# Scan decay factors in SBUF instead of PSUM, a state ring of two slots instead of three, and four PSUM banks in turn instead of two

### What is the reference?

```python
# state-space block (both layers), hidden_states = ctx, z = layernorm(x)
x = einsum('bld,ed->bel', ctx, in_proj_w)
x = silu(conv1d_causal(x, conv_w) + conv_b)                 # 4 taps, per channel
dt_low, Bm, Cm = split(einsum('bdl,ed->bel', x, x_proj_w))
dt = softplus(einsum('brl,dr->bdl', dt_low, dt_proj_w) + dt_proj_b)
A = -exp(A_log)
def step(state, (d, b, c, u)):
    dA = exp(d[..., None] * A)
    state = state * dA + (d * u)[..., None] * b[:, None, :]
    return state, einsum('bdn,bn->bd', state, c)
y = (scan(step) + D * x) * silu(z)
# feed-forward, layer 0: 8 routed experts (2 of 8 per token) and one shared, silu(h1) * h3
# feed-forward, layer 1: gelu(x Wg) * (x Wu), then Wd; Wg, Wu, Wd dequantised from 4-bit codes
x = x + tanh(g_xattn[0]) * ssm0(ctx, layernorm(x));  x = x + tanh(g_ffn[0]) * moe(layernorm(x))
x = x + tanh(g_xattn[1]) * ssm1(ctx, layernorm(x));  x = x + tanh(g_ffn[1]) * ffn(layernorm(x))
```

### What does the change do?

The decay factors dA get two SBUF tiles of their own, one for each channel half, in place of two PSUM banks. The ring of scan states hs goes from three slots to two, so that the scan of state s waits for the product hC of state s - 2 where it waited for that of s - 3. The two PSUM banks join the PB banks, so that four of them take turns: a piece waits for the reader of the fourth piece before it where it waited for that of the second.

```diff
-RBC, RU, RH, RC = 3, 2, 3, 3
+RBC, RU, RH, RC = 3, 2, 2, 3
...
+NB = 4
...
-    return {key: n % 2 for n, key in enumerate(keys)}
+    return {key: n % NB for n, key in enumerate(keys)}
...
+        dA = [sb(f"decay{n}", [P, HT]) for n in range(NJ)]
         hs = sb("hs", [P, RH, NJ, HT])
...
-        PB = [bank("PB0"), bank("PB1")]
+        PB = [bank(f"PB{n}") for n in range(NB)]
         Y = [bank("Y0"), bank("Y1")]
-        dA = [bank("dA0"), bank("dA1")]
         DN = [bank("DN0"), bank("DN1")]
...
-            reader = [None, None]
+            reader = [None] * NB
```

### Where does the old version spend its time?

The page is one execution under the profiler, slowest core; times in us unless marked ns, Lnnn a source line. Parts: engine busy times, 40 slices in busy tenths (PEclk is TensorE's granted clock), DMA queues, the critical chain, the costliest instruction groups (busy, mean ns, idle before and its releaser), DMA issues. The chain is left out here.

```text
span 600.8 us, 5123 instructions
## 1 busy us (share of the span) xinstructions
PE 520.9 (87%) x1434; PEld 264.4 (44%) x1434; DVE 447.2 (74%) x611; ACT 276.1 (46%) x459; POOL 287.9 (48%) x255
## 2 busy tenths in 40 slices
PE   5739947776999979999899989996998899999994
PEld 2213312234344334444444334433654455678883
DVE  2187789998596988898758799979889886354442
ACT  2464745433234552343333732336566483255542
POOL 0026417666164443674435445757456456245540
PEclk9759969875999998999899899998899999999999
DMA  7800000333021222412120413212322330010001
GB/s 236 286 17 0 7 17 0 88 105 122 19 78 63 61 84 72 138 53 88 53 71 23 139 50 109 88 55 84 101 90 92 88 88 0 2 35 1 1 1 35
DMA packets 26044, 41.14 MB, mean 68 GB/s; under 512 B 4424, under 2 KB 10232, under 8 KB 26016
## 3 DMA queue, kind: packets, MB, share of 16 engines
q1 hardware_dynamic: 26016, 40.82, 21.8%
HBM read 39.56 MB, written 1.25 MB: 68 GB/s over the span
## 5 line engine op out<-in xcount | busy, mean ns | idle before, releaser
L863 POOL TENSOR_TENSOR hC<-hs,Cs 128x512 f32<-128x512 f32 x128 | 176.8, 1398 | 149.8 <-DVE hs L1009 120.9
L1009 DVE TENSOR_TENSOR_SCAN hs<-dA,dBu 128x512 f32<-128x512 f32 x128 | 151.5, 1213 | 8.2 <-ACT dA L726 2.3
L504 PE MATMUL Y<-hC,id_sb 128*128 128x512 f32 x256 | 131.3, 638 | 7.7 <-POOL hC L863 7.5
L726 ACT ACTIVATE dA<-delta,nA 128x510 f32<-128x510 f32 x128 | 86.3, 686 | 74.4 <-DVE hs L1009 71.8
L588 PE MATMUL PB<-xT,wr 128*128 128x512 f32 x384 | 101.4, 412 | 4.6 <-DVE act_t L1128 3.5
L584 PE MATMUL PB<-xF,w_sb 128*128 128x512 f32 (+1 forms) x208 | 99.8, 625 | 1.5 <-DVE x_sb L1060 0.6
L588 PEld LDWEIGHTS PB<-xT,wr 128*128 128x128 f32 x384 | 72.5, 191 | 28.6 <-issue 6.5
L629 PE MATMUL DN<-act_t,w_sb 128*128 128x512 f32 (+1 forms) x168 | 78.5, 596 | 2.3 <-DVE act_t L1128 1.7
L504 PEld LDWEIGHTS Y<-hC,id_sb 128*128 128x128 f32 x256 | 49.0, 200 | 70.8 <-issue 50.6
L893 POOL TENSOR_TENSOR act_t<-thf,cbs 128x512 f32<-128x512 f32 (+1 forms) x26 | 36.5, 1404 | 84.9 <-ACT cbs L817 84.9
L1002 DVE TENSOR_TENSOR dBu<-du,Bs 128x1024 f32<-128x1024 f32 x48 | 67.6, 1409 | 0.1
(11 more groups left out here) (122 smaller groups left out, 578.7 us busy)
## 6 DMA issues: line engine op xcount, KB each, us to landing
Bs<-rows SPq DMA_DIRECT2D x48, 256.0 KB, 3.4
Cs<-rows SPq DMA_DIRECT2D x48, 256.0 KB, 3.2
w_sb<-in_w1T SPq DMA_DIRECT2D x1, 1584.0 KB, 10.1
w_sb<-in_w3T SPq DMA_DIRECT2D x1, 1584.0 KB, 13.4
w_sb<-in_w2T SPq DMA_DIRECT2D x1, 1536.0 KB, 17.0
sp_q<-in_ctxT SPq DMA_DIRECT2D x4, 256.0 KB, 2.4
x_sb<-in_x SPq DMA_DIRECT2D x1, 1024.0 KB, 6.8
pk<-in_pkG SPq DMA_DIRECT2D x4, 256.0 KB, 2.7
```

The costliest lines, as they stand in the source:

```text
L504: nc.tensor.matmul(Y[j][:, :], id_sb[:, :], hC[:, j, s % RC, :], start=False, stop=(n == DS - 1)).then_inc(y_done[j], 1)
L726: nc.scalar.activation(dA[j][:, :].rearrange("p (b l) -> p b l", b=HB)[:, :, 1:L], delta[:, ph % 2, j, :, 1:L], ACT.Exp, scale=nA[:, ph // ...
L863: nc.gpsimd.tensor_tensor(hC[:, j, s % RC, :], hs[:, s % RH, j, :], Cs[:, s % RBC, :], ALU.mult).then_inc(hc_ready, 1)
L1009: nc.vector.tensor_tensor_scan(hs[:, s % RH, j, :], dA[j][:, :], dBu[:, s % RU, j, :], 0.0, ALU.mult, ALU.add).then_inc(h_ready, 1)
```

### What were the times without the change?

| what | value |
|---|---|
| time, median of 3 runs | 608.9 us (606.44 to 706.61) |
| profiled execution: time / span | 602.61 us / 600.8 us |
| PE (TensorE) busy | 520.9 us, 87% |
| DVE (VectorE) busy | 447.2 us, 74% |
| POOL (GpSimd) busy | 287.9 us, 48% |
| ACT (ScalarE) busy | 276.1 us, 46% |
| scan, L1009, VectorE: dA in PSUM, dBu in SBUF | 128 of 1,213 ns |
| hC, L863, GpSimd: hs and Cs in SBUF | 128 of 1,398 ns |
| mean granted TensorE clock | 0.93 |

### What was predicted before the run?

It took TensorE, nearly full later on, and VectorE, holding back the first scans, to share the limit. 608.9 + 22 (first states) + 25 (later states) - 7 (banks) gave about 649 us, between 608 and 695.

### Faster or slower?

Change in run time: +6.7%.

| what | before | after |
|---|---|---|
| time, median | 608.76 us | 648.62 us (647.02 to 650.61, 4 runs) |
| ratio | | 1.067, 95% interval 1.0619 to 1.0721 |
| profiled execution, span | 600.8 us | 645.9 us |
| PE busy | 520.9 us | 536.7 us |
| DVE busy | 447.2 us | 512.0 us |

The change made the kernel 6.7% slower. One of the four runs before, of 706.61 us, was in a slow state and does not enter the ratio; the other three took 606.44 to 608.90 us. The first fence is the page's part 5 of the kernel after: the groups of instructions with their count, busy us, mean ns, and the idle time before them.

The account below looks back on a forecast made before the run.

Parts of the forecast that it names:

- The cause: Scans and GpSimd's hC: with both scan inputs in SBUF they exclude each other, costing 1.3 to 2.5 us more per state.
- The reading of the profile before: Two hC take 2.50 us undisturbed, 4.35 us beside zt and dBu from two SBUF tensors; beside the old scan 2.50 us.
- The rival on the other side: Scans may leave GpSimd room to read, leaving only the banks' gain, about 600 us; faster by over 2% 0.08, within 0.18.
- The first phase: The first 17 states or so, bound by VectorE, cost 1.3 us more each: 22 us.
- The later phases: The other 47 states want 2.5 us each, 118 us; after VectorE's idle time and other work, 25 us remain.
- The shorter ring: The state ring with fewer slots was said to work the same way as the exclusion; no separate size given.
- Four banks: TensorE's waits for a bank's reader, largest 5.1 us, all perhaps 10; 7 us may come back.

### Why was the prediction right in its total and wrong in two of its terms?

**The cause was named rightly.** The prediction said that a scan whose decays lie in SBUF reads two SBUF tensors and then excludes GpSimd's product hC, and that this would cost more than four banks return. That is the main cause, and runs show it. With the decays in SBUF, the ring of two slots and still two banks the kernel took 653.99 us against 605.92 us; with only the scan's other input moved to PSUM on top of that, 609.04 us. The scans took 1.61 us in the mean in the first of these and 1.21 us in the second. In the changed kernel a scan that met a running hC took 2.18 us, one that did not 1.19; with hC replaced by a fill that reads nothing, the scans fell to 1.30 us.

**The reading of the profile before held.** The forecast rested on one pair of hC in the old trace that took 4.35 us in place of 2.50 us, beside two VectorE instructions with two SBUF inputs, while hC beside the old scans kept 2.50 us. The same exclusion came to the scans. The Trainium skill, page "SBUF — State Buffer", section "Who interferes with whom", says that a VectorE instruction with two SBUF inputs contends with a GpSimd instruction that reads SBUF, and not with one that only writes it. The trace agrees for the large products: a scan took 2.18 us beside hC and 1.20 us beside the fill. Four scans beside rstd, a GpSimd instruction of 128x4 elements that reads SBUF, were not held off (1.20 to 1.22 us), so for so small an instruction the measurement differs from the first half. Under "SBUF: two separate sides" the same page of the Trainium skill calls it an exclusive lock that the first comer holds for its whole instruction. The trace agrees: in the changed kernel 53 of the 128 scans took 1.38 us or more, all of them had begun while a GpSimd product was running, and 51 ended 1.08 us after that product did. It holds the other way too: hC at 96.89 us, held off by a scan until 97.87 us, ended 1.07 us later and took 2.05 us where it takes 1.27 undisturbed.

**The rival on the other side did not come about.** It said that the scan, slower per element than dBu, might leave GpSimd room between its reads, for about 600 us. The scan at 1.2 us for 512 elements shuts hC out just the same.

**The first phase was put too high.** The work runs in four phases of 16 states; a state has two scans and two products hC, and a gate product on VectorE closes each phase. The forecast took the first 17 states to be bound by VectorE and charged 1.3 us for each, 22 us. The kernel was late by 8.9 us when the first phase's gate began (129.35 against 120.44 us). A state cost 0.97 us more in the dense stretch (4.50 against 3.53 us), since a successor's start overlaps the end of what holds it: a scan that was held off ended 1.08 us after its holder, where one takes 1.19 us alone. And the 8.9 us are only about nine such states' worth. VectorE had been idle for 25.1 of the 105.4 us from 15 us to the first gate, so it did not bind all 17 states; 5.6 us of its extra 14.5 us went into that idle time.

**The later phases were put too low.** The forecast let 47 states want 2.5 us each, 118 us, and had all but 25 us of it disappear in some 40 us of VectorE's idle time and beneath its other work. With the decays in SBUF and still two banks in turn, which is the loss alone, the kernel was 51.1 us late at its end (651.9 against 600.8), 42 us of it after the first gate. From the first gate to the last VectorE's busy time grew by 50 us (322.3 to 372.5), where 118 were wanted; its idle time there had been 61 us and not 40, and it took up only 9. So the want was put too high, and what would be absorbed was put too high by more. Part of the want had been paid before the change: dBu, VectorE's product ahead of the scans, took from two SBUF tensors 1,409 ns in the mean in the old kernel, against 1,196 for the dBu that reads one input from a bank, and in the changed kernel all 48 of them together took only 8.6 us more. An exclusion also holds up one engine or the other: in the changed kernel the scans grew by 48.9 us and hC by 40.0 us, yet the span grew by 45.1. Why so little of the idle time was used is not shown; a guess is that much of it lies behind another engine's delay, as the engines wait for each other in one fixed order.

**The ring and the banks.** The shorter ring was said to work the same way as the exclusion; alone it measured 1.0005 of before, so it added nothing there. Four banks were to return 7 us and returned 5.4 us between medians, 6 us between spans.

**The total owes its closeness to luck.** In spans of the profiled executions 9 + 42 - 6 is 45 us; between the medians the kernel lost 39.9 us, as the profiled execution of before, of 602.61 us, lay below its median of 608.76. The forecast of 22 + 25 - 7 came to 40, because one term's excess of 13 us covered most of the other's lack of 17.

**On TensorE** the 45.1 us are 29.3 us more idle (79.9 to 109.2) and 15.8 us more busy with the same 1,434 products. From 250 to 350 us TensorE was busy 95.2 us before and 90.2 after, and its mean granted clock was 0.97 before and 0.90 after, so more of the stretch ran at the lower of its two levels, 1.2 GHz and not 2.4. With the scan's other input in PSUM the mean clock over the span was back at 0.93.

### What carries over to other kernels?

Before moving an operand out of PSUM to win banks, look at the engines that read SBUF at the same time: a VectorE instruction with one input in PSUM ran beside GpSimd at full speed, and the same instruction with both in SBUF took turns with it. It hardly mattered which of the two inputs stayed in PSUM (605.92 and 609.04 us, against 653.99 with neither). To forecast the price, find one meeting of such instructions in the trace: here the later one lost nearly all that was left of the earlier one. Then count the meetings that are new, and do not take an engine's idle time for room: of VectorE's 61 us of idle time from the first gate to the last, 9 took up delay.

### What did the runs show of the hardware that was not expected?

The exclusion is hidden in the median: it was 1,225 ns after and 1,223 ns before, while the scan's mean went from 1,213 to 1,594 and its longest from 1,225 to 3,627 ns. What a held scan pays is sharp: 51 of the 53 slow scans ended between 1.07 and 1.09 us after the GpSimd product that held them. A small GpSimd instruction that reads SBUF did no such harm: four scans of the changed kernel began beside rstd (128x4 elements, 1.04 to 1.98 us) and took 1.20 to 1.22 us; why they were spared is not shown. A fill by GpSimd of the tile of hC (528 ns) left a scan beside it at 1.20 us. And ScalarE wrote the 510 decays of each partition in 686 ns into PSUM and in 718 ns into SBUF.
